# Cross-attention on 8 cores: V's projection moved behind the first score steps, the first K stack cut into pairs, one table load written by hand

## The chip, the cores and the metric

The kernel runs on the 8 cores of one Trainium2 chip. Each core takes one of the 8 batches; the cores exchange nothing. The metric is the device time in microseconds of the slowest core. Before the change it is 58.92 us, the median of 3 runs (58.91 to 58.99).

Engines are named as in the profile: PE is TensorE (PEld its weight loads), ACT is ScalarE, DVE is VectorE, POOL is GpSimd, SP is SyncE, which here only issues DMAs. A q behind a name (SPq, ACTq) means the engine's sequencer.

## The reference, cut to what matters

Attention with 16 heads of 16 dims, 512 queries and 512 keys, then an output projection, a residual and a layer norm. The shapes are x and ctx (8, 512, 256).

```
Q = (x   @ Wq.T + bq)   -> 16 heads of 16
K = (ctx @ Wk.T + bk)   -> 16 heads of 16
V = (ctx @ Wv.T + bv)   -> 16 heads of 16
attn    = softmax(Q K^T / 4)
output  = (attn V) @ W_o.T + b_o
y       = output + x
return (y - mean(y)) / sqrt(var(y) + 1e-5) * ln_gamma + ln_beta
```

## The kernel before

**Tiling.** Everything of a core lies in SBUF. Heads go in 4 groups of 4 (`GROUPS`, `GROUP`), and a group in 2 pairs. Keys are cut into 4 tiles of 128 (`T`). A score step s computes the scores of one pair of heads with one key tile: two matmuls into two PSUM banks, `scores[:, s % 3]`, a ring of three (`RING`). There are 32 steps; steps 0 to 7 belong to group 0, and even steps take the first pair (heads 0 and 1), odd ones the second pair. ACT then takes the exponential of each step's 128x1024 scores (L544), and `attend(n)` on PE multiplies the probabilities of steps 2n and 2n+1 with V (L366). There is no maximum to subtract: the scores are bounded, and a bound is computed beside the work (`find_peaks`, `find_bound`).

**Precision by parts.** Operands are held as a high part (fp32r) and a remainder. ACT writes the high part (`high`, `high_part`), DVE the remainder (`rest`, `rest_part`). For Q and K, the scores matmul adds up three terms (high by high, remainder by high, high by remainder) in one pass, because the terms are stacked along the partitions: row t of every four of `k_stack` and `q_stack` holds term t. These stacks are filled by DMAs inside SBUF (`term(g, t, of_q)`, 128 KB each), three for K and three for Q per group, from SP (`K_BY_SP`, `Q_BY_SP`) and from POOL (`K_BY_POOL`, `Q_BY_POOL`). Term 1 of K is K's remainder; terms 0 and 2 are its high part. The stacks are set to zero before (`stacks_cleared`).

**Order by hand.** All order is written out, with semaphores between engines. SP loads weights, x, ctx, then the bias of V (`v_bias`, 256 KB, the bias twice over), then issues the stacks of group 0, group 1 and so on. ACT: the high parts of x, Q block 0 (Q0), ctx, K block 0 (K0), the second Q weights (`W_Q1`), V's weights (`W_V`), K block 1, Q block 1, then 32 exponentials. DVE: the remainders in a similar order, and `add_v_bias`, which adds V's bias to two key tiles at a time and writes `v_ones`; it signals `v_ready`. PE: warm-up matmuls, projections Q0, K0, K1, the projection of Q block 1 from parts (`project_parts`, L291), `project_v` for key tiles 0 to 2 (L314 to L316, six matmuls a tile), score steps 0 and 1, `project_v(3)`, steps 2 and 3, step 4, `attend(0)`, step 5, step 6, `attend(1)` and so on. `attend(0)` waits for both halves of V (`v_ready` at 2). Step s waits for the exponential of step s - 3.

**The end.** After the last `attend`, DVE normalises the second half of the last group, PE computes four output tiles of 128 rows (L399 to L406), ACT takes their squares with sums (L516), POOL raises the variance to -0.5 (L799), DVE multiplies and adds (L718, L723), and SP stores. The program on ACT has two blocks: the exponentials lie in the first, the squares in `act_rest`. The compiler puts a table load ahead of the first exponential (L526) and one ahead of the first square (L516).

Lines to know: L231 loads, L246 and L252 the stacks from SP, L817 from POOL, L302 projections, L503 and L510 high parts, L569 and L574 remainders, L582 V's bias, L348 scores.

## Time and profile before

| what | value |
|---|---|
| median of 3 runs | 58.92 us |
| the profiled execution | 59.19 us |
| span of its slowest core (core 1) | 57.6 us |
| spans of the 8 cores | 56.2 to 57.6 us |
| mean granted clock of TensorE, by core | 0.982 to 1.000 |
| PE busy | 48.4 us (84%) |
| ACT busy | 39.9 us (69%) |
| DVE busy | 33.7 us (58%) |
| 32 exponentials (L544) | 29.4 us |
| table loads | 2 of 1.283 us each |

All times of rows count from the start of the core's span. The span leaves out 1.6 us that lie around it in the profiled execution. The share of busy time says little here, since the stages have different limits: inputs and projections up to about 18 us, the 32 steps of exponentials up to 47.9 us, and the output behind them. What matters is which wait ends last at the seams between those stages.

### The profile page before, as it was taken

Reading aid. Unit: us, or ns where it says so; the run is one execution under the profiler, and the core shown is the slowest. Engines: PE = TensorE matmul, PEld = TensorE weight load, DVE = VectorE, ACT = ScalarE, POOL = GpSimd, SP = SyncE. Lnnn points to the kernel's source line nnn. Section 1 sums busy time; section 2 is a strip of 40 time slices with the busy share of each in tenths; the row PEclk is TensorE's granted clock in tenths of the full one; section 3 lists DMA queues with packets and bytes.
Section 4 is the critical chain, followed back from the end, with each engine's and each line's share of the span. In section 5 each row is a group of like instructions: output and inputs, shape, how many; then the busy total and the mean of one; then the engine's idle time right before and its main releaser. Section 6 shows DMA issues by size and latency. Waiting matters only on the chain.

```text
span 57.6 us, 1183 instructions; the slowest of 8 cores (56.2 to 57.6 us)
## 1 busy us (share of the span) xinstructions
PE 48.4 (84%) x322; PEld 22.6 (39%) x322; DVE 33.7 (58%) x81; ACT 39.9 (69%) x53; POOL 14.3 (25%) x24
## 2 busy tenths in 40 slices
PE   0499991899899979999999999999999998997000
PEld 0134420445596623232332223223455454994000
DVE  0878932709964498007683019989876373709840
ACT  0903504848512999999999999999999992396100
POOL 2699900303749000000000970000000000009400
PEclk9999999999999999999999999999999999999995
DMA  0495896882899989889994000000000000000162
GB/s 0 124 169 182 208 262 216 314 216 70 191 229 188 282 235 306 274 102 188 284 318 151 26 6 11 0 0 0 0 0 17 0 0 6 0 0 0 36 237 91
DMA packets 3992, 7.11 MB, mean 123 GB/s; under 512 B 656, under 2 KB 1424, under 8 KB 3984
## 3 DMA queue, kind: packets, MB, share of 16 engines
q1 hardware_dynamic: 3568, 5.97, 39.7%
q0 software_dynamic: 416, 1.05, 7.1%
q8 instruction: 3, 0.05, 0.4%
q14 instruction: 5, 0.04, 0.3%
HBM read 3.35 MB, written 0.52 MB: 67 GB/s over the span
## 4 chain that ended last, share of the span: by engine, by line
PE 32%; issue 21%; ACT 20%; DMA 12%; DVE 5%; SPq 3%; POOL 1%; ACTq 0%; DVEq 0%; POOLq 0%
ACT probs L544 16%; DMA cT<-ctx_t 12%; PE pv L366 10%; PE scores L348 10%; PE scores L302 3%; SPq L231 3%; ACT L516 2%; PE pv L314 2%; DVE residual L718 1%; POOL rstd L799 1%; PE pv L315 1%; PE pv L316 1%; ACT k_parts L510 1%; DVE cT_lo L569 1%; PE pv L379 1%
## 5 line engine op out<-in xcount | busy, mean ns | idle before, releaser
L544 ACT ACTIVATE probs<-scores 128x1024 f32<-128x1024 f32 x32 | 29.4, 1200 | 2.3 <-PE scores L348 2.3
L348 PE MATMUL scores<-q_stack,k_stack 64*128 64x512 f32 (+1 forms) x80 | 14.2, 418 | 0.4 <-ACT probs L544 0.4
L366 PE MATMUL pv<-probs,v_ones 128*32 128x512 f32 x96 | 12.8, 605 | 0.0
L348 PEld LDWEIGHTS scores<-q_stack,k_stack 64*128 64x128 f32 x80 | 7.2, 183 | 13.1 <-issue 12.5
L799 POOL TENSOR_TENSOR rstd<-var,minus_half 128x1 f32<-128x1 f32 x4 | 2.1, 548 | 17.8 <-ACT squares L516 17.8
L836 POOL TENSOR_TENSOR residual<-residual,end_rows 128x1024 f32<-128x1024 f32 x1 | 2.4, 2381 | 13.1 <-DMA residual<-x_rows 13.1
L420 PE MATMUL pv<-warm 128*128 128x512 bf16 x8 | 3.6, 627 | 2.3 <-DVE warm L735 2.3
L302 PE MATMUL scores<-cT,qk_w 128*128 128x512 f32 x8 | 3.7, 601 | 1.4 <-DMA cT<-ctx_t 1.4
L379 PE MATMUL pv<-probs,v_ones 128*32 128x256 f32 x64 | 4.3, 384 | 0.2 <-ACT probs L544 0.2
L619 DVE STREAM_TRANSPOSE turned<-pv 128x512 f32<-128x512 f32 (+1 forms) x5 | 3.0, 607 | 2.3 <-PE pv L379 1.8
L684 DVE BATCH_NORM_STATS2 residual_stats<-residual 128x6 f32<-128x256 f32 x4 | 1.4, 415 | 3.4 <-POOL residual L836 3.4
L510 ACT ACTIVATE q_parts<-scores,qk_bias 128x512 fp32r<-128x512 f32 x2 | 1.4, 688 | 2.8 <-PE scores L302 2.1
L817 POOL DMA_DIRECT2D q_stack<-q_parts x4 | 2.1, 533 | 4.5 <-ACT q_parts L510 4.2
L302 PE MATMUL scores<-xT,qk_w 128*128 128x512 f32 x4 | 3.2, 943 | 0.0
L503 ACT CAST xT_hi<-xT 128x512 fp32r<-128x512 f32 x2 | 1.2, 618 | 2.6 <-DMA xT<-x_t 2.6
L302 PEld LDWEIGHTS scores<-cT,qk_w 128*128 128x128 f32 x8 | 1.4, 188 | 3.9 <-issue 3.8
L366 PEld LDWEIGHTS pv<-probs,v_ones 128*32 128x32 f32 x96 | 1.9, 108 | 2.7 <-issue 2.5
L574 DVE SCALAR_TENSOR_TENSOR q_parts<-scores,qk_bias,q_parts 128x512 fp32r<-128x512 f32 x2 | 1.5, 750 | 2.3 <-ACT q_parts L510 2.3
L817 POOL DMA_DIRECT2D k_stack<-k_parts x4 | 2.1, 528 | 2.8 <-ACT k_parts L510 2.8
L516 ACT ACT_TABLE_LOAD x1 | 1.3, 1283 | 2.1 <-PE pv L406 2.1
L314 PE MATMUL pv<-v_w_hi,cT_hi 128*128 128x256 f32 x8 | 2.4, 304 | 0.2 <-DVE v_w_lo L569 0.2
L420 PEld LDWEIGHTS pv<-warm 128*128 128x128 bf16 x8 | 1.0, 138 | 4.0 <-issue 4.0
(92 smaller groups left out, 71.8 us busy)
## 6 DMA issues: line engine op xcount, KB each, us to landing
q_stack<-q_parts SPq DMA_DIRECT2D x8, 128.0 KB, 4.1
k_stack<-k_parts SPq DMA_DIRECT2D x8, 128.0 KB, 4.7
xT<-x_t SPq DMA_DIRECT2D x2, 256.0 KB, 3.9
cT<-ctx_t SPq DMA_DIRECT2D x2, 256.0 KB, 7.3
q_stack<-q_parts POOLq DMA_DIRECT2D x4, 128.0 KB, 4.0
k_stack<-k_parts POOLq DMA_DIRECT2D x4, 128.0 KB, 4.5
residual<-x_rows SPq DMA_DIRECT2D x1, 512.0 KB, 7.7
end_rows<-end_rows_in SPq DMA_DIRECT2D x1, 384.0 KB, 6.8
```

Of the source, the lines that this page charges most:

```text
L302: last = nc.tensor.matmul(qk_bank[n], qk_w[:, n, c], data[:, c], start=c == 0, stop=c == C - 1)
L314: nc.tensor.matmul(bank, cT_hi[:, c, rows], v_w_hi[:, c], start=c == 0, stop=False)
L348: last = nc.tensor.matmul(scores[:, s % RING, bank, col:col + q1 - q0], k_stack[rows_of(head), head // 2, kt * P:(kt + 1) * P], q_stack[ro ...
L366: last = nc.tensor.matmul(pv[LANES * j:LANES * (j + 1), g % 2, :], v_ones[:, kt, GROUP * g + j, :], probs[:, n % PROBS, j, :], start=kt == ...
L379: last = nc.tensor.matmul(context_bank(g, q0, q1)[LANES * j:LANES * (j + 1)], v_ones[:, kt, GROUP * g + j, :], probs[:, n % PROBS, 2 * par ...
L420: nc.tensor.matmul(pv[:, 0, :], warm[:, 0:P], warm[:], start=True, stop=True)
L516: nc.scalar.activation(squares[:, t], y_eps[t], ACT.Square, scale=D ** -0.5, accum_out=var[:, t:t + 1]).then_inc(var_ready, 1)
L544: nc.scalar.activation(probs[:, n % PROBS, 2 * part:2 * part + 2, :], scores[:, s % RING], ACT.Exp, scale=SCORE_SCALE).then_inc(probs_read ...
L619: nc.vector.transpose(turned[:, b0:b1].rearrange("p n r -> p (n r)"), context_bank(g, b0 * LANES, b1 * LANES)).then_inc(pv_copied, 1)
L799: nc.gpsimd.tensor_tensor(rstd[:, t:t + 1], var[:, t:t + 1], minus_half[:], ALU.pow).then_inc(rstd_ready, 1)
L817: pool.dma_start(*term(g, t, of_q)).then_inc(done[g], 16)
L836: nc.gpsimd.tensor_tensor(residual[:], residual[:], o_bias.unsqueeze(1).to_broadcast([P, T, D]), ALU.add).then_inc(bias_added, 1)
```

## The change

Six edits go together.

1. PE's order: `project_v` for key tiles 0, 1, 2 and 3 is no longer ahead of step 0. Tile 0 stands behind step 1, tiles 1 and 2 behind step 2, tile 3 behind step 3.
2. SP's order for group 0: the load of V's bias moves behind the stack of group 0. The K remainder (term 1) is issued in two halves, one for each pair of heads (`term_of_pair`), the second with a semaphore of its own, `second_pair_stacked`, for which step 1 waits.
3. The third K term of group 0 (term 2) is issued by ACT, directly behind K0's high part, and no longer by POOL. POOL's group 1 now waits for `second_pair_stacked` (before: for K0's remainder).
4. V's bias is loaded once (128 KB) and broadcast in `add_v_bias`.
5. DVE writes the remainder of the second half of ctx (`CTX1`) ahead of K0's remainder, no longer behind W_Q1's.
6. ACT's table for Exp is loaded by a hand-written instruction ahead of everything, and the compiler adds none of its own.

```diff
-V_FIRST = 3
+V_BEHIND = {1: (0,), 2: (1, 2), 3: (3,)}
...
+        def term_of_pair(t, pair):
+            rows = slice(pair, GROUP_ROWS, SLOTS)
+            return k_stack[t::ROWS_OF_A_DIM, pair, :].bitcast(F32), k_parts[rows, 0, K_TERMS[t], :].bitcast(F32)
...
+            def stack_first_group():
+                sp.wait_ge(stacks_cleared, 2 * BLOCKS)
+                sp.wait_ge(part_high, Q0 + 1)
+                sp.dma_start(*term(0, 0, True)).then_inc(q_stacked[0], 16)
+                sp.wait_ge(part_rest, Q0 + 1)
+                sp.dma_start(*term(0, 2, True)).then_inc(q_stacked[0], 16)
+                sp.wait_ge(part_high, K0 + 1)
+                sp.dma_start(*term(0, 0, False)).then_inc(k_stacked[0], 16)
+                sp.wait_ge(part_rest, K0 + 1)
+                sp.dma_start(*term_of_pair(1, 0)).then_inc(k_stacked[0], 16)
+                sp.dma_start(*term_of_pair(1, 1)).then_inc(second_pair_stacked, 16)
...
+            stack_first_group()
             load(v_bias[:], v_bias_in.partition_broadcast(P), v_bias_loaded)
-            stack_group(0)
             stack_group(1)
...
-                    pe.wait_ge(k_stacked_pool[g], 16 * len(K_BY_POOL))
+                    if g == 0:
+                        pe.wait_ge(k_stacked_act, 16)
+                    else:
+                        pe.wait_ge(k_stacked_pool[g], 16 * len(K_BY_POOL))
...
+                if s == 1:
+                    pe.wait_ge(second_pair_stacked, 16)
...
-                    for t in range(V_FIRST):
-                        project_v(t)
...
                     for s in range(SPLIT):
                         score(s)
-                        if s == 1:
-                            for t in range(V_FIRST, T):
-                                project_v(t)
+                        for t in V_BEHIND.get(s, ()):
+                            project_v(t)
...
+                    nc.scalar.preload_act_table(ACT.Exp)
                     to_the_rest = act.mark_branch_hint_location()
...
                     high_part(K0)
+                    act.wait_ge(stacks_cleared, 2 * BLOCKS)
+                    act.wait_ge(part_high, K0 + 1)
+                    act.dma_start(*term(0, 2, False)).then_inc(k_stacked_act, 16)
                     high(W_Q1)
...
                     rest(CTX0)
+                    rest(CTX1)
                     rest_part(K0)
                     rest(W_Q1)
-                    rest(CTX1)
                     rest(W_V)
...
-                        pool.wait_ge(part_rest, K0 + 1)
+                        pool.wait_ge(second_pair_stacked, 16)
+                        pool.wait_ge(part_high, K0 + 1)
```

PE's order before, from the last products of key tile 2 of V on: steps 0 and 1 are the four matmuls of rows 2 and 3 (L348).

```order
L316 MATMUL pv<-v_w_lo,cT_hi 128x256
L348 MATMUL scores<-q_stack,k_stack 128x512 [waits k_stacked_0,k_stacked_pool_0,q_stacked_0,q_stacked_pool_0]
L348 MATMUL scores<-q_stack,k_stack 128x512 x3
L314 MATMUL pv<-v_w_hi,cT_hi 128x256
L315 MATMUL pv<-v_w_hi,cT_lo 128x256
L316 MATMUL pv<-v_w_lo,cT_hi 128x256
L314 MATMUL pv<-v_w_hi,cT_hi 128x256
L315 MATMUL pv<-v_w_hi,cT_lo 128x256
L316 MATMUL pv<-v_w_lo,cT_hi 128x256
L348 MATMUL scores<-q_stack,k_stack 128x512 [waits part_rest]
L348 MATMUL scores<-q_stack,k_stack 128x512
```

The same place on PE after the change (scores are L372, V is L333 to L335), from the last product of Q block 1 on.

```order
L310 MATMUL scores<-xT_hi,q_w_lo 128x512
L372 MATMUL scores<-q_stack,k_stack 128x512 [waits k_stacked_0,k_stacked_act,q_stacked_0,q_stacked_pool_0]
L372 MATMUL scores<-q_stack,k_stack 128x512
L372 MATMUL scores<-q_stack,k_stack 128x512 [waits second_pair_stacked]
L372 MATMUL scores<-q_stack,k_stack 128x512
L333 MATMUL pv<-v_w_hi,cT_hi 128x256 [waits ctx0_high,ctx0_rest,ctx1_high,ctx1_rest,w_v_high,w_v_rest]
L334 MATMUL pv<-v_w_hi,cT_lo 128x256
L335 MATMUL pv<-v_w_lo,cT_hi 128x256
L333 MATMUL pv<-v_w_hi,cT_hi 128x256
L334 MATMUL pv<-v_w_hi,cT_lo 128x256
L335 MATMUL pv<-v_w_lo,cT_hi 128x256
L372 MATMUL scores<-q_stack,k_stack 128x512 [waits part_rest]
```

Eighteen matmuls of V that stood ahead of step 0 now stand behind steps 1 and 2, and the six of tile 3 between steps 3 and 4.

And at the step before `attend(0)`, still PE, after the change: the last products of tile 3, step 4, then the first `attend` with its wait for V.

```order
L335 MATMUL pv<-v_w_lo,cT_hi 128x256
L372 MATMUL scores<-q_stack,k_stack 128x512 [waits probs_ready]
L372 MATMUL scores<-q_stack,k_stack 128x512
L390 MATMUL pv<-probs,v_ones 32x512 [waits probs_ready,v_ready]
L390 MATMUL pv<-probs,v_ones 32x512 x3
L372 MATMUL scores<-q_stack,k_stack 128x512 [waits probs_ready]
```

Before the change steps 2, 3 and 4 stood between tile 3 and `attend(0)`; now only step 4 does.

ACT's order before, from the high part of K0 (L510) to that of K1.

```order
L510 ACTIVATE k_parts<-scores,qk_bias 128x512 [waits projected]
L503 CAST q_w_hi<-qk_w 128x256 [waits w_k1_loaded]
L503 CAST v_w_hi<-v_w 128x512 [waits w_v_loaded]
L510 ACTIVATE k_parts<-scores,qk_bias 128x512 [waits projected]
L510 ACTIVATE q_parts<-scores,qk_bias 128x512 [waits projected]
```

And after it.

```order
L531 ACTIVATE k_parts<-scores,qk_bias 128x512 [waits projected]
L557 DMA k_stack<-k_parts 32x2x512 [waits stacks_cleared,part_high]
L524 CAST q_w_hi<-qk_w 128x256 [waits w_k1_loaded]
L524 CAST v_w_hi<-v_w 128x512 [waits w_v_loaded]
L531 ACTIVATE k_parts<-scores,qk_bias 128x512 [waits projected]
L531 ACTIVATE q_parts<-scores,qk_bias 128x512 [waits projected]
```

One DMA issue, which waits for ACT's own result, stands ahead of four instructions that PE and DVE wait for.

## Rows read from the trace of the kernel before

**Rows 1.** The page's first line: span of the profiled core.

```profile
span 57.6 us, 1183 instructions; the slowest of 8 cores (56.2 to 57.6 us)
```

**Rows 2.** Chain of waits, core 1, in order of time: start us, us, what.

```profile
2.93 7.18 DMA cT<-ctx_t
10.10 0.14 issue
...
31.17 0.85 PE scores L348 x4
...
46.47 1.40 ACT probs L544
```

**Rows 3.** Timeline of ACT, core 1, 0 to 26: start, us, what [idle before].

```profile
12.88 0.39 ACT L503 CAST q_w_hi<-qk_w 128x256 fp32r<-128x256 f32 x1
...
15.39 0.69 ACT L510 ACTIVATE q_parts<-scores,qk_bias 128x512 fp32r<-128x512 f32 x1 [0.69 <-PE scores L291]
18.42 8.36 ACT L544 ACTIVATE probs<-scores 128x1024 f32<-128x1024 f32 x9 [2.34 <-PE scores L348]
```

**Rows 4.** Timeline of PE, core 1, 0 to 26 us.

```profile
13.63 0.75 PE L291 MATMUL scores<-xT_hi,q_w_hi 128*128 128x512 f32 x2
...
15.52 0.35 PE L314 MATMUL pv<-v_w_hi,cT_hi 128*128 128x256 f32 x1 [0.22 <-DVE v_w_lo L569]
...
17.82 0.73 PE L348 MATMUL scores<-q_stack,k_stack 64*128 64x512 f32 x4
18.49 0.39 PE L314 MATMUL pv<-v_w_hi,cT_hi 128*128 128x256 f32 x1
...
19.39 0.73 PE L348 MATMUL scores<-q_stack,k_stack 64*128 64x512 f32 x4
20.51 0.49 PE L348 MATMUL scores<-q_stack,k_stack 64*128 64x512 f32 x2 [0.38 <-ACT probs L544]
20.93 1.06 PE L366 MATMUL pv<-probs,v_ones 128*32 128x512 f32 x8
21.93 0.91 PE L348 MATMUL scores<-q_stack,k_stack 64*128 64x512 f32 x4
```

**Rows 5.** Timeline of SP's queue, core 1, 0 to 26 us.

```profile
13.06 1.38 SPq L252 DMA_DIRECT2D k_stack<-k_parts  x2
```

**Rows 6.** The same in two narrow windows, to part issues that are merged.

```profile
13.90 0.53 SPq L252 DMA_DIRECT2D k_stack<-k_parts  x1
...
16.58 2.25 SPq L252 DMA_DIRECT2D k_stack<-k_parts  x1
```

**Rows 7.** Timeline of POOL, core 1, 0 to 26 us: the third K term.

```profile
13.54 0.53 POOL L817 DMA_DIRECT2D k_stack<-k_parts  x1 [2.76 <-ACT k_parts L510]
```

**Rows 8.** Issues to landing (last number), windows at 13.0, 13.6, 14.2, 18.0 us.

```profile
k_stack<-k_parts SPq DMA_DIRECT2D x1, 128.0 KB, 2.3
...
k_stack<-k_parts POOLq DMA_DIRECT2D x1, 128.0 KB, 3.1
...
k_stack<-k_parts SPq DMA_DIRECT2D x1, 128.0 KB, 3.0
...
k_stack<-k_parts SPq DMA_DIRECT2D x1, 128.0 KB, 6.5
```

**Rows 9.** Timeline of DVE, core 1: V's second half gets its bias.

```profile
19.57 0.69 DVE L582 TENSOR_TENSOR v_ones<-pv,v_bias 128x512 f32<-128x512 f32 x1 [1.46 <-PE pv L316]
```

**Rows 10.** Timeline of ACT, window at 23.2 us: the exponential of step 5.

```profile
22.96 1.07 ACT L544 ACTIVATE probs<-scores 128x1024 f32<-128x1024 f32 x1
```

**Rows 11.** Timeline of ACT, core 1, 44 us to the end.

```profile
49.95 1.28 ACT L516 ACT_TABLE_LOAD   x1 [2.09 <-PE pv L406]
...
53.01 0.39 ACT L516 ACTIVATE squares<-scores 128x257 f32<-128x257 f32 x1 [0.54 <-PE scores L406]
```

**Rows 12.** The last of POOL, same stretch.

```profile
53.62 0.55 POOL L799 TENSOR_TENSOR rstd<-var,minus_half 128x1 f32<-128x1 f32 x1 [0.16 <-ACT squares L516]
```

**Rows 13.** Timeline of DVE, 44 us to the end: the last result tile.

```profile
55.04 0.48 DVE L723 SCALAR_TENSOR_TENSOR result<-residual,rstd,end_rows 128x256 f32<-128x256 f32 x1 [0.17 <-DVE residual L718]
```

More of the change, by code:

```diff
@@ L92, in cross_attention @@
         qk_bias = sb("qk_bias", [P, 4])
-        v_bias = sb("v_bias", [P, 2 * D])
+        v_bias = sb("v_bias", [P, D])
         end_rows = sb("end_rows", [P, 3, D])
@@ L166, in cross_attention @@
             for n in ("k_stacked", "k_stacked_pool", "q_stacked", "q_stacked_pool")]
+        k_stacked_act, second_pair_stacked = sem("k_stacked_act"), sem("second_pair_stacked")
         v_ready = sem("v_ready")
@@ L231, in load @@
                 sp.dma_start(dst, src).then_inc(done, 16)
+            def stack_first_group():
[9 more added lines that the diff above has]
+                sp.dma_start(*term_of_pair(1, 1)).then_inc(second_pair_stacked, 16)
             def stack_group(g):
                 b = g // BLOCKS
-                if g == 0:
-                    sp.wait_ge(stacks_cleared, 2 * BLOCKS)
                 if g == BLOCKS:
@@ L582, in add_v_bias @@
                 nc.vector.tensor_tensor(
-                    v_ones[:, 2 * half:2 * half + 2, :, 0:DK].rearrange("p t h d -> p (t h) d"),
-                    pv[:, half].rearrange("p (h d) -> p h d", d=DK),
-                    v_bias[:].rearrange("p (h d) -> p h d", d=DK), ALU.add).then_inc(v_ready, 1)
+                    v_ones[:, 2 * half:2 * half + 2, :, 0:DK],
+                    pv[:, half].rearrange("p (t h d) -> p t h d", t=2, d=DK),
+                    v_bias[:].rearrange("p (h d) -> p h d", d=DK).unsqueeze(1).to_broadcast([P, 2, HEADS, DK]),
+                    ALU.add).then_inc(v_ready, 1)
             def find_peaks():
@@ L809, in stack_group @@
                 for terms, n, of_q, done in ((Q_BY_POOL, (Q0, Q1)[b], True, q_stacked_pool),
-                                             (K_BY_POOL, (K0, K1)[b], False, k_stacked_pool)):
-                    if g % BLOCKS == 0:
+                                             (() if g == 0 else K_BY_POOL, (K0, K1)[b], False, k_stacked_pool)):
+                    if g % BLOCKS == 0 and terms:
                         pool.wait_ge(part_high, n + 1)
                     elif g == 1 and of_q:
-                        pool.wait_ge(part_rest, K0 + 1)
+                        pool.wait_ge(second_pair_stacked, 16)
+                        pool.wait_ge(part_high, K0 + 1)
                     for t in terms:
@@ L860, in build @@
             given("w_qk0", (2, P, C, P)), given("w_kq1", (P, 2, C, P)), given("w_v", (P, C, D)), given("w_o", (P, C * D + P + PAIRS)),
-            given("qk_bias_in", (P, 4)), given("v_bias_in", (2 * D,)), given("end_rows_in", (3 * D,))]
+            given("qk_bias_in", (P, 4)), given("v_bias_in", (D,)), given("end_rows_in", (3 * D,))]
     cross_attention(nc, *args, nc.dram_tensor("out", (S, D), F32, kind="ExternalOutput").ap())
@@ L893 @@
     shared = {"w_qk0": w_qk[0:2], "w_kq1": w_qk[2:].transpose(1, 0, 2, 3), "w_v": rows_in(w[2 * D:].T), "w_o": np.concatenate([w_o.reshape(P, C * D), consts], axis=1), "qk_bias_in": qk_bias,
-              "v_bias_in": np.concatenate([bias[2 * D:], bias[2 * D:]]),
+              "v_bias_in": bias[2 * D:],
               "end_rows_in": np.concatenate([np.asarray(a) for a in (L0_xattn_b_o, L0_xattn_ln_gamma,
```

## The prediction, made before the changed kernel ran

> **What bounds the kernel now.** I read the page first for the span of the slowest core, 57.6 us on core 1 [rows 1], then the chain of waits. Three stretches stand in it. Up to about 18 us it is the load of ctx, which lands at 2.93 + 7.18 = 10.1 us, the projections behind it, and V. Then 32 exponentials follow without a gap: the first starts at 18.42 after 2.34 us of idle time, the last at 46.47 [rows 2, 3], (46.47 - 18.42) / 31 = 0.905 us apart. Last comes the output. The chain puts much of the middle on PE (still at 31.17 us), although ACT never idles there [rows 2]: the two engines run almost level. So the third thing to read is the lead of PE over ACT. Step 5 is the place to look, because it stands behind `attend(0)`: PE starts its scores at 21.93 [rows 4]. From step 0 I know how long scores need until ACT starts on them: 18.42 - 17.82 = 0.60 us [rows 3, 4]. Step 5 could thus start on ACT at 22.53, and starts at 22.96 [rows 10]. The lead is 0.43 us, no more. Whatever PE has to do between steps 0 and 5 beyond 0.43 us stalls ACT, and from then on ACT has no slack to win it back: it shifts the end.
>
> **The change at the end of the kernel.** The second table load, 1.28 us at 49.95, disappears: the squares can start at 49.95 [rows 11]. It does not pay 1.28. The square of the fourth tile starts at 53.01 after 0.54 us of idle time, released by PE [rows 11], load or no load. Behind it the power runs from 53.62 to 54.17 [rows 12]. Today the last result starts at 55.04 [rows 13] since DVE is behind with four tiles that all came late. Without the load DVE has done three tiles by then, and the last one starts 0.09 us behind the power, at 54.26. Saved: 55.04 - 54.26 = **0.78 us**. What is late next is PE's fourth output tile. The first table load moves ahead of a wait for data that takes longer anyway: nothing.
>
> **The change at the start: what step 0 waits for.** V's three tiles lie between 15.52 and 17.82 [rows 4], 2.3 us. With them gone, PE is free for step 0 at about 15.2 (the six products from 13.63 on are 0.23 to 0.35 apart), and the stack decides. Its K terms landed at 13.06 + 2.3 = 15.4, 13.54 + 3.1 = 16.6 and 13.90 + 3.0 = 16.9 [rows 5 to 8]. So moving V alone can gain 17.82 - 17.0 = 0.8 us for step 0. In the new kernel the high part is issued as before; ACT issues the third term at about 13.06 instead of POOL at 13.54; SP issues the remainder of the first pair at 13.90 and of the second pair 0.53 later, at 14.43 [rows 6]. The bytes are the same, 384 KB, and the three landings show them arriving 0.6 to 0.75 us per 128 KB when they compete. From 15.4 on that gives the third term at 16.0 to 16.1, the first pair at 16.4, the second pair at 16.8. Bounds for the second pair, for which I have no row at 64 KB: 14.43 + 3.0 = 17.4 if it takes as long as today's third term; 16.4 if half the size saves 0.3 us of the shortest landing, 2.3. I take 16.8, between them and on the count of bytes. A landing reaches PE 0.14 us later [rows 2]. Step 0 then starts at 16.55 (before: 17.82), and step 1, which needs the second pair, at **16.94**.
>
> **What ACT's DMA costs.** SP's issue of such a term takes 0.53 us [rows 6], and ACT must first see its own result land. The high part of W_Q1 moves from 12.88 to about 13.06 + 0.53 + 0.05 = 13.64. PE's products for Q block 1 move with it, from 13.63 [rows 4] to 13.64 + 0.39 + 0.14 = 14.17, by 0.54; PE is free at 15.75 instead of 15.2, still ahead of 16.55: hidden by the wait for the stack, and 0.5 us dearer if that wait is ever gone. Q block 1's high part moves from 15.39 [rows 3] to 15.93; DVE's remainder behind it ends near 17.5, ahead of step 2, which waits for it and cannot start before 18.1. Behind ACT's issue are also V's weights and K block 1: needed late. The remainder of CTX1 moves into a gap of DVE ahead of K0's high part: nothing.
>
> **What V costs where it now stands.** From two steps at 17.82 and tile 3 at 18.49, a step costs PE 0.33; from 18.49 to 19.39, a tile between steps costs 0.90; a second tile directly behind, six matmuls 0.12 apart, 0.72 [rows 4]. From step 1 on: step 1 0.33, tile 0 0.90, step 2 0.33, tiles 1 and 2 1.62, step 3 0.33, tile 3 0.90. Step 4 starts 4.41 us after step 1. A wait is added in effect, though not in the code: `attend(0)` needs tile 3 with its bias. Today DVE starts that addition at 19.57, 0.18 after step 2 has started behind tile 3, and takes 0.69 [rows 9]; steps 2 to 4 on PE cover it. Now only step 4 does: `attend(0)` starts 0.18 + 0.69 + 0.15 = 1.02 after step 4. Queued behind it is step 5, and ACT waits for that. The bias, issued at about 14.96 by SP, lands near 18.0 if it takes the 3.0 us of its neighbours [rows 8], ahead of V's first addition near 19.6; it is hidden by tiles 0 and 1 on PE. `attend(0)` takes 1.00 (20.93 to 21.93) [rows 4], and the scores of step 5 are on ACT 0.60 later.
>
> **The sum at step 5.** 16.94 + 4.41 + 1.02 + 1.00 + 0.60 = **23.97 us**, against 22.96 [rows 10]: +1.01. ACT starts 1.27 us earlier on step 0 and idles before steps 3 and 5 for more than that. Behind step 5 the pace is level again and nothing is won back. With the end: +1.01 - 0.78 = **+0.23 us**. On the profiled execution this is a span of 57.8 and 59.4 in all; on the median, which lies 0.27 below that execution, 58.92 + 0.23 = **59.15 us**. By the bounds of the second pair (16.4 and 17.4) the sum goes from 58.75 to 59.75. Even with step 0 waiting for nothing at all (PE free at 15.75, step 1 at 16.08) step 5 would come 0.15 later than today: the change moves work that PE, not ACT, is short of, and only PE's idle time can pay for it.
>
> **The later group.** Group 1's last K piece took 2.25 us to issue and 6.5 to land, at 16.58 + 6.5 = 23.1 [rows 6, 8]; step 8 wants it at 24.1 today and about 25.5 now. SP reaches it some 1.1 us later, behind one issue more and the bias, but POOL's DMAs, which shared the engines with it, start later too (they wait for the second pair, 16.8). I put nothing down for it; its upper bound is 1.1 us late, which 25.5 still covers.
>
> **Rivals.** (1) *The stack is early.* The half-size pieces land by 16.55, so step 1 starts before 16.7 and the loss at step 5 is under 0.78. Price: down to -0.6 us (step 0 bound by PE alone), 58.3; more likely 58.7. The point from which it decides is a landing of the second pair 2.1 us after its issue. For it: the lone term took 2.3 at twice the size, and the bias no longer runs ahead of the stacks. Against it: three others are under way, and those took 3.0. The same rival takes in an earlier landing of ctx on the slow cores, for which I see no reason, as the bias is queued behind ctx.
> (2) *Two issues at one moment share a unit.* SP and ACT issue at 13.06 together. If one waits for the other, ACT is held to 14.1, the pieces of the remainder go out at 14.1 and 14.65, and step 1 starts 0.2 to 0.5 later: 59.35 to 59.65. Against it: POOL's issue at 13.54 and SP's at 13.90 overlap and both take 0.53 [rows 6, 7], but POOL's is of another kind in the page's list of queues. The Trainium skill, "DMA: Bandwidth & Descriptors", section "Queues, rings and completion order", says that SP and ACT each own a row of rings but no descriptor generator of their own, which speaks for this rival; no row here has both issuing.
> (3) *V's bias is late.* With the 6.5 us of the slowest K piece [rows 8] it lands at 21.5; both additions then end near 22.9, 0.7 behind the 22.2 of the sum: 59.8. Less likely, since that piece went out into full queues; a late stack of group 1 would cost on the same side.
> (4) *The load stays*, the squares being reloaded for: 0.78 us dearer, 59.93. The order of the changed kernel shows one load on ACT alone.
>
> **How the numbers follow.** Forecast 0.50, rival (1) 0.23, (2) 0.17, (3) 0.07, (4) 0.03. A measurement can tell 0.2%, 0.12 us, from no change. Of the forecast's 0.50, 0.33 lies above 59.04, 0.15 within 0.12 and 0.02 below; rival (1) is faster but for 0.02; the others slower. Slower 0.60, same 0.17, faster 0.23. The range takes most of (1) and (2): 58.5 to 59.75.
>
> **What would show it.** In the profile after: no table load behind the exponentials, and the last result 0.09 us behind the power. Step 0 at about 16.5 on core 1, step 1 at 16.9. Idle time of ACT before the exponentials of steps 3 (about 0.8 us) and 5 (about 1.4 us), none later. `attend(0)` released by DVE's V addition, about 1.0 us behind step 4. ACT's q_w_hi 0.7 us later. I am wrong if ACT shows no gap between the first exponentials, if step 1 starts before 16.6, or if V's tiles take less than 0.9 us between steps.

## The result and the profile after

The changed kernel takes 59.82 us (median of 20 runs, 58.98 to 61.59); the kernel before, run beside it, takes 59.19 us (20 runs). The ratio is **1.0101**, with a 95% interval from 1.0064 to 1.0138: it is 1.0% slower, about 0.6 us. Forecast were +0.23 us. The direction is right, the size is less than half of what was measured. Of the 0.67 us between the forecast of 59.15 and 59.82, 0.27 lie in the kernel before itself, which took 58.92 when the forecast was made and 59.19 here.

In some executions of every kernel a few cores show a lower granted clock and the time is some per cent longer: the medians here are over all executions, the ratios over those without it.

The profiled execution took 59.59 us, 0.40 more than the one before. That understates the loss, because ctx landed 0.29 us earlier in it: 2.92 + 6.89 = 9.81 us, against 10.10 [rows 2]. So from here on **marks** count from the end of K0's high part on ACT, behind which all that differs starts. Before, that end is 12.29 + 0.69 = 12.98 us on core 1. First the ACT timeline of the kernel before (one row not shown above), then that of the changed kernel on core 5, its slowest (span 58.0 us): start, us, what [idle before].

```profile
12.29 0.69 ACT L510 ACTIVATE k_parts<-scores,qk_bias 128x512 fp32r<-128x512 f32 x1 [0.82 <-PE scores L302]
```

```profile
11.99 0.69 ACT L531 ACTIVATE k_parts<-scores,qk_bias 128x512 fp32r<-128x512 f32 x1 [0.83 <-PE scores L321]
12.76 0.60 ACTq L557 DMA_DIRECT2D k_stack<-k_parts  x1
13.46 0.41 ACT L524 CAST q_w_hi<-qk_w 128x256 fp32r<-128x256 f32 x1 [0.78 <-ACT k_parts L531]
...
17.05 2.86 ACT L569 ACTIVATE probs<-scores 128x1024 f32<-128x1024 f32 x3 [0.45 <-PE scores L372]
20.77 1.03 ACT L569 ACTIVATE probs<-scores 128x1024 f32<-128x1024 f32 x1 [0.86 <-PE scores L372]
22.10 1.02 ACT L569 ACTIVATE probs<-scores 128x1024 f32<-128x1024 f32 x1 [0.31 <-PE scores L372]
24.11 2.86 ACT L569 ACTIVATE probs<-scores 128x1024 f32<-128x1024 f32 x3 [0.98 <-PE scores L372]
```

Where one row of nine exponentials stood [rows 3], there are now four, with 0.86 us of idle time ahead of step 3's, 0.31 ahead of step 4's and 0.98 ahead of step 5's, all released by PE's scores. ACT starts on step 0 at mark 17.05 - 12.68 = 4.37 (before 18.42 - 12.98 = 5.44), and on step 5 at 24.11 - 12.68 = 11.43 (before 22.96 - 12.98 = 9.98): 1.07 earlier at step 0, **1.45 later at step 5**. No idle time follows, and nothing is won back. The four cores that end last in the changed kernel (0, 3, 5 and 7) agree within 0.04 us on both marks; on the other four, where K0's high part is ready about 1 us earlier, step 0 starts 0.1 to 0.5 later by marks, and they still end earlier.

PE's timeline in the same stretch tells who is short. The rows left out are V's matmuls, 0.12 us apart (0.19 to 0.23 between the first two of a block).

```profile
14.22 0.69 PE L310 MATMUL scores<-xT_hi,q_w_hi 128*128 128x512 f32 x2 [0.61 <-ACT q_w_hi L524]
...
16.46 0.73 PE L372 MATMUL scores<-q_stack,k_stack 64*128 64x512 f32 x4 [0.64 <-DMA k_stack<-k_parts]
17.24 0.35 PE L333 MATMUL pv<-v_w_hi,cT_hi 128*128 128x256 f32 x1
...
18.12 0.50 PE L372 MATMUL scores<-q_stack,k_stack 64*128 64x512 f32 x2
18.54 0.39 PE L333 MATMUL pv<-v_w_hi,cT_hi 128*128 128x256 f32 x1
...
20.17 0.49 PE L372 MATMUL scores<-q_stack,k_stack 64*128 64x512 f32 x2
20.60 0.39 PE L333 MATMUL pv<-v_w_hi,cT_hi 128*128 128x256 f32 x1
...
21.51 0.49 PE L372 MATMUL scores<-q_stack,k_stack 64*128 64x512 f32 x2
22.52 1.07 PE L390 MATMUL pv<-probs,v_ones 128*32 128x512 f32 x8 [0.52 <-DVE v_ones L607]
23.52 0.73 PE L372 MATMUL scores<-q_stack,k_stack 64*128 64x512 f32 x4
```

PE idles 0.64 us ahead of step 0 and 0.52 ahead of `attend(0)`; in between it never waits. Step 1 starts at 16.76, within the row of four. The starts give the steps of the sum: step 1 to V 17.24 - 16.76 = 0.48, tile 0 18.12 - 17.24 = 0.88, step 2 to V 18.54 - 18.12 = 0.42, step 3 to V 20.60 - 20.17 = 0.43, tiles 1 and 2 20.17 - 18.54 = 1.63, tile 3 0.91, step 4 to `attend(0)` 1.01, `attend(0)` 1.00.

How the stack came in: SP's queue, then the last number of each issue, us to landing, in windows at 12.7 and 14.7 us.

```profile
12.76 0.53 SPq L249 DMA_DIRECT2D k_stack<-k_parts  x1
13.61 0.48 SPq L251 DMA_DIRECT2D k_stack<-k_parts  x1
14.14 0.57 SPq L252 DMA_DIRECT2D k_stack<-k_parts  x1
```

```profile
k_stack<-k_parts ACTq DMA_DIRECT2D x1, 128.0 KB, 3.0
k_stack<-k_parts SPq DMA_DIRECT2D x1, 128.0 KB, 2.4
...
v_bias<-v_bias_in SPq DMA_DIRECT2D x1, 128.0 KB, 3.6
k_stack<-k_parts SPq DMA_DIRECT2D x1, 64.0 KB, 2.2
```

And the chain of waits between K0's remainder and steps 0 and 1: start, us, what.

```profile
13.61 2.40 DMA k_stack<-k_parts
16.00 0.45 issue
16.46 0.73 PE scores L372 x4
```

The first pair lands at 16.00, and step 0 starts 0.45 us later. Before, 0.14 us lay between ctx's landing and PE [rows 2], and that is what the sum took. What fills the rest is seen in the waits, which PE's weight-load queue takes in turn. First the source lines of step 0's four, then the two lines of V's six (count, duration in ns, first and last start; the first start of each of the four is group 0's):

```profile
L348 PEldq EVENT_SEMAPHORE  x4: 51/51/51, 16.0 to 39.1; - x4
L350 PEldq EVENT_SEMAPHORE  x1: 51/51/51, 16.1 to 16.1; - x1
L353 PEldq EVENT_SEMAPHORE  x4: 51/51/51, 16.2 to 39.4; - x4
L354 PEldq EVENT_SEMAPHORE  x4: 51/51/51, 16.4 to 39.5; - x4
```

```profile
L330 PEldq EVENT_SEMAPHORE  x3: 51/51/51, 16.6 to 17.0; - x3
```

```profile
L331 PEldq EVENT_SEMAPHORE  x3: 51/51/51, 16.7 to 17.1; - x3
```

V's six waits, all long met, start from 16.60 to 17.13: 0.106 us each. Step 0's four start at 16.03, 16.14, 16.24 and 16.35. In the source the one for the first pair stands first, so the other three are taken behind its landing: 3 x 0.106 = 0.32, and that is what lies between 0.45 and 0.14.

At the end: POOL's last power, DVE's last result.

```profile
54.81 0.55 POOL L825 TENSOR_TENSOR rstd<-var,minus_half 128x1 f32<-128x1 f32 x1 [0.45 <-ACT squares L537]
```

```profile
55.46 0.48 DVE L749 SCALAR_TENSOR_TENSOR result<-residual,rstd,end_rows 128x256 f32<-128x256 f32 x1 [0.18 <-POOL rstd L825]
```

No table load is left behind the exponentials, and the last result stands 55.46 - 54.81 - 0.55 = 0.10 behind the power. It starts at mark 42.78, before at 55.04 - 12.98 = 42.06 [rows 13]: **+0.72**.

### The profile page after: what moved, and what is told of

It is laid out like the page before. It is cut to its first block, busy times and chain, and to the rows that moved or that the text cites. A ratio compares the mean times of both kernels' runs of the same rounds, so it can differ in the third digit from the quotient of the medians.

```text
span 58.0 us, 1186 instructions; the slowest of 8 cores (56.8 to 58.0 us)
## 1 busy us (share of the span) xinstructions
PE 48.0 (83%) x322; PEld 22.1 (38%) x322; DVE 35.6 (61%) x81; ACT 39.3 (68%) x52; POOL 13.8 (24%) x23
## 3 DMA queue, kind: packets, MB, share of 16 engines
HBM read 3.22 MB, written 0.52 MB: 64 GB/s over the span
## 4 chain that ended last, share of the span: by engine, by line
PE 52%; DMA 16%; issue 10%; ACT 9%; DVE 3%; SPq 3%; ACTq 1%; POOL 1%; DVEq 0%; POOLq 0%
PE pv L390 17%; PE scores L372 16%; DMA cT<-ctx_t 12%; ACT probs L569 7%; DMA k_stack<-k_parts 4%; PE scores L321 3%; SPq L238 3%; PE pv L333 3%; PE scores L430 2%; PE scores L423 2%; PE pv L335 2%; PE pv L334 2%; DVE k_parts L599 1%; DVE v_ones L607 1%; ACT k_parts L531 1%
## 5 line engine op out<-in xcount | busy, mean ns | idle before, releaser
L372 PE MATMUL scores<-q_stack,k_stack 64*128 64x512 f32 (+1 forms) x80 | 14.0, 415 | 0.6 <-DMA k_stack<-k_parts 0.6
L372 PEld LDWEIGHTS scores<-q_stack,k_stack 64*128 64x128 f32 x80 | 7.0, 184 | 13.1 <-issue 12.5
L656 DVE TENSOR_TENSOR context<-turned,recip 128x256 f32<-128x256 f32 (+1 forms) x5 | 3.5, 699 | 0.5
L607 DVE TENSOR_TENSOR v_ones<-pv,v_bias 128x512 f32<-128x512 f32 x2 | 1.4, 692 | 3.5 <-PE pv L335 3.5
L390 PEld LDWEIGHTS pv<-probs,v_ones 128*32 128x32 f32 x96 | 1.9, 108 | 3.5 <-issue 3.3
L333 PE MATMUL pv<-v_w_hi,cT_hi 128*128 128x256 f32 x8 | 2.5, 318 | 0.1
L403 PEld LDWEIGHTS pv<-probs,v_ones 128*32 128x32 f32 x64 | 1.8, 108 | 1.8 <-issue 1.0
L321 PE MATMUL scores<-xT,qk_w 128*128 128x512 f32 x4 | 2.4, 720 | 0.0
```

Of the source, the lines that this page charges most:

```text
L321: last = nc.tensor.matmul(qk_bank[n], qk_w[:, n, c], data[:, c], start=c == 0, stop=c == C - 1)
L333: nc.tensor.matmul(bank, cT_hi[:, c, rows], v_w_hi[:, c], start=c == 0, stop=False)
L372: last = nc.tensor.matmul(scores[:, s % RING, bank, col:col + q1 - q0], k_stack[rows_of(head), head // 2, kt * P:(kt + 1) * P], q_stack[ro ...
L390: last = nc.tensor.matmul(pv[LANES * j:LANES * (j + 1), g % 2, :], v_ones[:, kt, GROUP * g + j, :], probs[:, n % PROBS, j, :], start=kt == ...
L403: last = nc.tensor.matmul(context_bank(g, q0, q1)[LANES * j:LANES * (j + 1)], v_ones[:, kt, GROUP * g + j, :], probs[:, n % PROBS, 2 * par ...
L656: nc.vector.tensor_tensor(context[:, b0:b1, r:r + DK], turned[:, b0:b1, 0:DK], recip[:, b0:b1].unsqueeze(2).to_broadcast([P, b1 - b0, DK]) ...
```

## The experiments

Ten more kernels ran, one of them twice. The table gives the marks of one core each, the one whose rows are shown or the slowest at full clock, and the ratio to the kernel before. In one sitting, that of the runs "last wait last" to "two ahead, full", the kernel before took 60.49 us itself and no ratio is given; these four are read by marks.

| kernel | core | step 0 | step 1 | step 4 | exp. of step 5 | last result | median us | ratio |
|---|---|---|---|---|---|---|---|---|
| before | 1 | 4.84 | 5.18 | 7.53 | 9.98 | 42.06 | 59.19 | |
| after | 5 | 3.78 | 4.08 | 8.83 | 11.43 | 42.78 | 59.82 | 1.0101 |
| table only | 3 | 4.85 | 5.18 | 7.53 | 9.99 | 41.30 | 58.61 | 0.9822 |
| V behind only | 7 | 4.30 | 4.61 | 9.26 | 11.88 | 43.91 | 64.29 | 1.084 |
| after, V ahead | 1 | 5.26 | 5.60 | 7.94 | 10.40 | 41.72 | 59.09 | 0.9951 |
| after, V in twos | 3 | 3.80 | 4.11 | 8.46 | 11.07 | 42.41 | 59.84 | 1.0047 |
| after, last wait last | 4 | 3.50 | 3.90 | 8.82 | 11.43 | 42.77 | 59.59 | |
| after, third term on POOL | 7 | 4.78 | 5.09 | 9.82 | 12.44 | 43.71 | 63.76 | |
| two ahead, table | 1 | 4.33 | 4.63 | 7.18 | 9.95 | 41.28 | 59.67 | |
| two ahead, full | 7 | 4.06 | 4.37 | 6.91 | 9.68 | 40.96 | 59.77 | |
| after, V's waits early | 4 | 3.49 | 3.82 | 8.53 | 11.14 | 42.50 | 59.45 | 1.007 |
| two ahead, spread | 4 | 4.06 | 4.36 | 7.30 | 9.58 | 40.83 | 57.78 | 0.9769 |
| table only, again | 7 | 4.86 | 5.19 | 7.55 | 10.00 | 41.31 | 58.57 | 0.9837 |

**Table only: the end by itself.**

```diff
+                    nc.scalar.preload_act_table(ACT.Exp)
                     to_the_rest = act.mark_branch_hint_location()
```

> The kernel before with the hand-written table load alone. Times are counted from the end of K0's high part on ACT. Theory (end: only PE's fourth output tile is late next): the exponential of step 5 stays at 9.98, the last result comes 0.77 us earlier (41.3 instead of 42.06), the time falls by 0.75 to 0.8 us, 1.3%. Rival (the whole load counts): 1.28 us. Rival (the gain needs the new start): nothing.

Measured: 0.9822 (0.9744 to 0.99), the second time 0.9837 (0.9759 to 0.9915). On core 3 the exponentials stand where they stood, and the last result moves from 42.06 to 41.30, by 0.76. (On cores 0, 1 and 7 of this run the products for Q block 1 already start 0.8 to 1.0 later, and the marks behind them are 0.6 to 0.9 later; the second run has all but two cores where core 3 is.) The forecast term was 0.78, though the load is 1.28 us long. In ACT's timeline of core 3 the first square follows the exponentials behind 2.10 us of waiting for PE, and nothing of ACT's own is in the gap:

```profile
48.67 0.39 ACT L516 ACTIVATE squares<-pv 128x257 f32<-128x257 f32 x1 [2.10 <-PE pv L406]
```

Of the two rivals, the whole load of 1.28 us and nothing at all, neither holds. This one edit is the whole gain of the change. What the other five cost together is 42.78 - 41.30 = 1.48.

**V behind only: the order on the kernel before.**

```diff
-V_FIRST = 3
+V_BEHIND = {1: (0,), 2: (1, 2), 3: (3,)}
```

> The kernel before with V's four tiles behind steps 1, 2 and 3 and nothing else. Theory (PE's chain sets step 5, and V behind the steps lengthens it): step 0 near 4.35, 0.45 behind the landing of the K remainder at 3.90; step 4 then 4.74 behind step 1; the exponential of step 5 near 12.0, 2.1 us later than before, and the time 2.0 us longer. Rival (the loss of the change came from its new DMA order): step 5 within 0.3 us of 9.98 and the time within 0.3 us.

Measured: 1.084 (1.0759 to 1.092), 4.9 us where 2.0 were expected. On core 7, whose clock is undisturbed, step 5's exponential is 11.88 - 9.98 = 1.90 late, as expected. What was not expected is seen in PE's timeline of core 5, and in its busy time by stretch (us, busy time and count of PE, PEld, DVE, ACT, POOL, then the granted clock):

```profile
17.23 0.73 PE L348 MATMUL scores<-q_stack,k_stack 64*128 64x512 f32 x4 [2.03 <-DMA k_stack<-k_parts]
```

```profile
17.50:25.00 7.50, 7.50 (x32) 5.75 (x29) 0.69 (x1) 3.99 (x4) 1.12 (x3) 0.54 0.87 245
25.00:30.00 5.00, 4.49 (x36) 1.37 (x35) 3.22 (x6) 3.33 (x4) 0.00 (x0) 1.00 0.84 224
```

With V gone, PE idles 2.03 us ahead of step 0. Then the granted clock is 0.54 between 17.5 and 25.0 us, nearly all of it at the lower of the two levels, 1.2 GHz, and V's matmuls lie there 0.21 instead of 0.12 apart. The last result of that core starts at mark 46.86, against 43.91 on core 7. On three more cores (2, 3 and 6) the clock fell behind 2.00 to 2.07 us of idle time, for a shorter time, and the last result comes at 45.37 to 45.44. Cores 0, 4 and 7 idled 2.00 to 2.19 us and kept 1.00 up to 40 us. (On core 1 it had fallen earlier, ahead of K0's end, and stayed at 1.00 behind 1.71 us of idle time at this place.) So the idle time alone doesn't decide. The four that fell had also idled 0.48 to 1.48 us ahead of K0's projection, the three others at most 0.25; but core 3 of the run with the third term on POOL fell without any idle time there, so what decides stays open. In the changed kernel PE idles 1.74 us ahead of K0's projection on core 5, then only 0.61 and 0.64 us, and its clock stays at 1.00.

**After, with V ahead again: the stack's edits and the table.**

```diff
-V_BEHIND = {1: (0,), 2: (1, 2), 3: (3,)}
+V_FIRST, V_BEHIND = 3, {1: (3,)}
...
+                    for t in range(V_FIRST):
+                        project_v(t)
```

> The changed kernel with V where it was (tiles 0 to 2 ahead of step 0, tile 3 behind step 1). Theory: PE is free for V at 3.05, step 0 at 5.4, the exponential of step 5 at 10.5 (set by ACT's own pace from step 0 on), 0.5 later than before because ACT's DMA issue holds up the projection from parts; with the end's 0.77 the time is 0.25 us under before and 1.0 us under the changed kernel. Rival (new DMA order is to blame): the time stays at the changed kernel's, 0.6 us above before.

Measured: 0.9951 (0.9917 to 0.9984), as expected. The rival, by which the new DMA order is to blame for the whole loss, falls. The kernel beats both before and after, but not the table alone: its last result is 41.72 - 41.30 = 0.42 later. With V ahead nothing waits for the stack, and what ACT's DMA costs is no longer hidden behind that wait. ACT's timeline and PE's, core 1:

```profile
13.29 0.61 ACTq L559 DMA_DIRECT2D k_stack<-k_parts  x1
14.01 0.40 ACT L526 CAST q_w_hi<-qk_w 128x256 fp32r<-128x256 f32 x1 [0.79 <-ACT k_parts L533]
```

```profile
14.77 0.70 PE L310 MATMUL scores<-xT_hi,q_w_hi 128*128 128x512 f32 x2 [0.62 <-ACT q_w_hi L526]
```

The issue holds ACT for 0.61, and 14.77 - 14.41 = 0.36 lie between q_w_hi's end and PE, where the forecast put 0.14: the wait for q_w_hi is the first of three there, and PE takes two more behind it. The kernel before has the same three and the same 0.36, from 12.88 + 0.39 to 13.63 [rows 3, 4]. The products for Q block 1 start at mark 1.55, before at 0.65: 0.90 later, forecast 0.54. V starts only 3.01 - 2.54 = 0.47 later, since PE had waited for DVE's remainders before, 0.22 us ahead of V alone [rows 4], and no longer does.

The two runs and the two kernels make a square. Step 5's exponential, with V ahead: 9.98 without the stack's edits, 10.40 with them (+0.42). With V behind: 11.88 without, 11.43 with (-0.45). Each edit's sign hangs on the other.

**V in twos: is it the lone step that is dear?**

```diff
-V_BEHIND = {1: (0,), 2: (1, 2), 3: (3,)}
+V_BEHIND = {1: (0, 1), 3: (2, 3)}
```

> The changed kernel with V's tiles in two blocks, 0 and 1 behind step 1, 2 and 3 behind step 3. Theory (a lone step between two V blocks costs PE 0.43 us, two steps in a row 0.67, each change between V and scores costs about 0.2 us beyond the columns): step 4 starts 4.24 behind step 1 instead of 4.74, the exponential of step 5 at 10.9 instead of 11.44, the time 0.5 us under the changed kernel. Rival (it is the total of V's columns alone): step 4 still 4.6 to 4.7 behind step 1.

Measured: 1.0047 (1.0001 to 1.0092). Step 1 to step 4 takes 8.46 - 4.11 = 4.35 (after: 4.75; expected 4.24, by the rival 4.6 to 4.7). The PE rows of core 3:

```profile
19.41 0.73 PE L372 MATMUL scores<-q_stack,k_stack 64*128 64x512 f32 x4
20.07 0.39 PE L333 MATMUL pv<-v_w_hi,cT_hi 128*128 128x256 f32 x1
```

Two steps together take 20.07 - 19.41 = 0.66, 0.33 each as in the forecast; a lone one in front of V takes 0.42 to 0.43. Of the 0.40 saved, 0.42 + 0.43 - 0.66 = 0.19 lie in steps 2 and 3, and 0.20 in V, which takes 1.59 + 1.63 = 3.22 in two blocks instead of 3.42 in three. What is measured is a price for switching between scores and V: fewer switches, less loss. The last result is 0.37 earlier than in the changed kernel, of 0.5 expected; the intervals of the two ratios overlap.

**Last wait last: the order of PE's four waits.**

```diff
-                    pe.wait_ge(k_stacked[g], 16 * len(K_BY_SP))
...
                     pe.wait_ge(q_stacked_pool[g], 16 * len(Q_BY_POOL))
...
+                    pe.wait_ge(k_stacked[g], 16 * len(K_BY_SP))
```

> The changed kernel with the four waits ahead of step 0 in another order on PE: K's remainder, which lands last, is waited for last and not first. Counted from the end of K0's high part. Theory (PE works off its waits one by one, 0.106 us each, so three met ones behind the late one cost 0.3 us): step 0 at 3.47 instead of 3.79; step 1 at 3.8 instead of 4.09, 0.14 behind the second pair; the exponential of step 5 at 11.15 instead of 11.44; the time 0.3 us under the changed kernel. Rival (0.45 us is what a landing takes to reach PE here): no shift.

Measured: step 0 starts at 3.50, 0.28 earlier, but step 5 stays at 11.43. The chain on core 4:

```profile
15.59 0.14 issue
15.73 0.89 PE scores L372 x4
16.62 0.16 issue
16.78 0.36 PE pv L333
```

The 0.45 behind the landing is now 0.14: the reading of the waits holds, and the rival, that a landing takes 0.45 to reach PE here, falls. But step 1 now waits for the second pair, and V's six waits stand behind that wait. They take until 16.72, where in the changed kernel they lay under the four matmuls of steps 0 and 1. V starts at mark 4.56 in both. The gain at step 0 is lost again in the next waits in line.

**V's waits early: the order of waits of the run above, with V's six waits ahead of step 0.**

```diff
                     project_parts()
+                    for n in (CTX0, CTX1, W_V):
+                        pe.wait_ge(high_ready[n], 1)
+                        pe.wait_ge(rest_ready[n], 1)
...
-                if t == 0:
-                    for n in (CTX0, CTX1, W_V):
-                        pe.wait_ge(high_ready[n], 1)
-                        pe.wait_ge(rest_ready[n], 1)
```

> The changed kernel with PE's four waits for the stack in the order in which they are met, as in the run with the last wait last, and with V's six waits moved from key tile 0 to the place ahead of step 0. All times count from the end of K0's high part on ACT. In the changed kernel, and with the last wait last, V's first matmul starts at 4.56: the six waits stand behind step 1's own wait and PE's weight-load queue passes one in 0.106 us, so 7 x 0.106 lie between the second pair's landing (3.8 on the run with the last wait last) and V. If that queue is what makes a step ahead of V dearer than its forecast of 0.33 us, V now starts 0.25 to 0.3 behind step 1, at about 4.15, step 4 at 8.4 instead of 8.8, the exponential of step 5 at 11.0 instead of 11.4, the last result at 42.4 instead of 42.8. Rival: the gap between step 1 and V is the change from 64-row score matmuls to 128-row ones of V, and the waits lie under it; then V starts 0.4 to 0.47 behind step 1 as before and step 5 stays at 11.4 (all that changes is 0.1 or less).

Measured: 1.007 (1.0033 to 1.0107), step 5 at 11.14 and the last result at 42.50: 0.28 earlier than after, of 0.4 expected. PE on core 4:

```profile
16.16 0.81 PE L368 MATMUL scores<-q_stack,k_stack 64*128 64x512 f32 x4 [0.34 <-DMA k_stack<-k_parts]
16.90 0.39 PE L329 MATMUL pv<-v_w_hi,cT_hi 128*128 128x256 f32 x1
...
17.81 0.49 PE L368 MATMUL scores<-q_stack,k_stack 64*128 64x512 f32 x2
18.23 0.39 PE L329 MATMUL pv<-v_w_hi,cT_hi 128*128 128x256 f32 x1
```

Step 1's first matmul starts at 16.48 (mark 3.82), so V stands 0.42 behind it, and V behind step 2 stands 18.23 - 17.81 = 0.42 behind too. Both theories are right in part. The waits put V 0.48 behind step 1 in the changed kernel and 0.65 with the last wait last; freed of them it is 0.42, not the 0.25 to 0.3 that I expected. What makes up the 0.42 is not shown. In the run with V behind only, step 1 follows step 0 with no wait between them, the six waits lie under these four matmuls, and V stands only 0.35 behind step 1 (core 7: 4.61 to 4.96). So 0.42 goes with a step that stands alone, as steps 2 and 3 do, and as step 1 does behind the wait for its own half of the stack.

**The third term back on POOL.** Cut to the two lines that leave ACT; POOL issues it again, and PE waits for POOL's.

```diff
-                    act.wait_ge(part_high, K0 + 1)
-                    act.dma_start(*term(0, 2, False)).then_inc(k_stacked_act, 16)
```

> The changed kernel with the third K term of group 0 issued by POOL as before, so ACT issues no DMA. Theory: the projection from parts starts at 0.65 instead of 1.55, but that was hidden; step 0 waits for the third term until 4.0 instead of 3.79, step 5's exponential comes at 11.6, time 0.2 us above the changed kernel. PE then idles 1.7 us ahead of step 0 instead of 0.6, and where the granted clock falls to 0.5 behind that idle time, as on five cores of the run with V behind the steps alone, the time rises by 1.5 us or more. Rival (ACT's issue is what delays the start): step 5 earlier, time at least 0.3 us under the changed kernel.

Measured on core 1, the slowest: step 0 starts at mark 4.17, 0.39 later than after, since the first pair takes 2.79 us to land beside POOL's piece instead of 2.40. That is the smaller part. PE idles 1.68 us ahead of step 0, and the granted clock falls as with V behind only. PE's timeline and the clock by stretch:

```profile
16.46 0.81 PE L369 MATMUL scores<-q_stack,k_stack 64*128 64x512 f32 x4 [1.68 <-DMA k_stack<-k_parts]
```

```profile
17.00:20.00 3.00, 3.00 (x14) 2.12 (x12) 0.00 (x0) 2.42 (x3) 2.93 (x6) 0.56 1.02 241
```

On that core the clock was below 1.00 already ahead of step 0, so this run can't tell what the issue on ACT is worth by itself. On core 7, at 1.00 up to 40 us though PE had idled 2.46 us ahead of step 0, step 0 comes at 4.78 (the pair lands 3.2 us behind its issue there) and step 5 at 12.44, 1.0 later than after. The rival expected step 5 earlier; no core shows that.

**Two tiles ahead, two behind step 1.** First the kernel before with the table load and `V_FIRST = 2`; then also with ctx's remainder early and the waits in the order in which they are met ("full").

```diff
-V_FIRST = 3
+V_FIRST = 2
```

> The kernel before with the hand-written table load and two tiles of V ahead of step 0 instead of three, the other two behind step 1. Theory (PE should do just as much V ahead as fits before the stack lands at 3.90): step 0 at 4.35 instead of 4.84, the exponential of step 5 at 9.5, set by ACT's pace from step 0, last result 1.25 us earlier than before; time 1.2 to 1.3 us under before (2.1%). Rival (any V behind the steps costs what it gains): 0.77 us under before, as with the table load alone.

> As the kernel with two tiles ahead and the hand-written load, and in addition the remainder of the second half of ctx early on DVE and the waits ahead of each group's first step in the order in which they are met. Theory: V starts at 2.25 instead of 2.55, step 0 at 4.05, the exponential of step 5 at 9.2, time 1.5 us under before (2.6%). Next late would be group 1's stack (lands at 10.15, wanted at 10.4) and W_o (lands at 11.2, wanted at 11.7): if one of them is later, up to 0.5 us less.

Measured: 41.28 and 40.96 for the last result, that is 0.02 and 0.34 earlier than with the table alone, less than expected of both: the first came out as its rival had it. ACT on core 7 of the second one:

```profile
17.37 1.94 ACT L545 ACTIVATE probs<-scores 128x1024 f32<-128x1024 f32 x2 [1.57 <-PE scores L348]
19.66 6.52 ACT L545 ACTIVATE probs<-scores 128x1024 f32<-128x1024 f32 x7 [0.35 <-PE scores L348]
```

ACT idles ahead of step 2, for which PE is late: two tiles lie behind step 1, and step 2 starts 1.97 after it (mark 6.34). In the second run cores 2 and 3 had a granted clock of 0.81 from 13.6 us on, and core 2 set the time of the profiled execution (59.55, a span of 58.0); the marks are of one of the other six, whose spans are 54.5 to 56.4 us.

**Two tiles ahead, one behind step 1, one behind step 2.** All else is as in "full".

```diff
-                        if s == 1:
-                            for t in range(V_FIRST, T):
-                                project_v(t)
+                        if s in (1, 2):
+                            project_v(V_FIRST + s - 1)
```

> The kernel before with one table load, CTX1's remainder early, the waits in order and key tiles 0 and 1 ahead of step 0, as in the run of that name, but with tile 2 behind step 1 and tile 3 behind step 2, instead of both behind step 1. From the end of K0's high part: with both behind step 1, step 0 starts at 4.04, step 2 at 6.33, and ACT gets step 2 at 6.93 where it could have taken it at 6.45; that 0.5 us of idle time is all that keeps step 5's exponential at 9.66. Spread, step 2 starts at 5.3, step 3 at 6.4, step 4 at 7.0, attend(0) at 7.4 (the bias of the second half ends near 7.25), step 5 at 8.4; ACT then never waits, and step 5's exponential starts at 4.64 + 5 x 0.905 = 9.2, the last result at 40.5 (before 42.06: -1.56). Rival: PE has no more to give behind step 5 (it runs level with ACT), and the gain of 0.45 over both-behind-step-1 shrinks to 0.1 or less by the last exponential: the last result at 40.9. Rival 2: attend(0) waits for the bias until 8 and step 5's exponential stays near 9.7.

> The kernel before with the table load alone, again, as a measure for the spread version on the same chip. From the end of K0's high part: the last result at 41.3, the exponential of step 5 at 9.98. The spread version should be 0.8 us faster than this one, and this one 0.77 us faster than the kernel before.

Measured: **0.9769** (0.972 to 0.9818), beside 0.9837 for the table only: 0.0068 x 59.35 = 0.40 us between them, and by the marks 41.31 - 40.83 = 0.48. (The medians, 57.78 and 58.57, lie further apart, since they are over all executions.) It has the lowest ratio of this study, with a caution: the intervals of the two overlap, so that it beats the table alone is not shown by the times. ACT's row merges nine exponentials, with gaps of under 0.1 us, but step 5's comes at 9.58, not 9.2. Its rival 2 tells why. ACT, DVE and PE of core 4:

```profile
17.78 8.69 ACT L544 ACTIVATE probs<-scores 128x1024 f32<-128x1024 f32 x9 [1.55 <-PE scores L348]
```

```profile
20.26 0.69 DVE L582 TENSOR_TENSOR v_ones<-pv,v_bias 128x512 f32<-128x512 f32 x1 [2.45 <-PE pv L316]
```

```profile
21.09 1.06 PE L366 MATMUL pv<-probs,v_ones 128*32 128x512 f32 x8 [0.28 <-DVE v_ones L582]
```

`attend(0)` waits for V's second half again, 0.28 us: 20.26 + 0.69 + 0.14 = 21.09. The tiles end later than expected, since step 1 with tile 2 takes PE 1.27 and step 2 with tile 3 takes 1.33, where the expectation had about 0.95 and 1.1. Over both tiles behind step 1, spreading gained 0.13 at the end, not 0.45.

## Why the prediction was right and wrong

The working by its own steps, in marks (the forecast's times less 12.98):

| step of the sum | forecast | measured | off |
|---|---|---|---|
| first pair lands | 3.42 | 3.32 | -0.10 |
| landing to PE | 0.14 | 0.45 | +0.31 |
| second pair lands | 3.82 | 3.66 | -0.16 |
| step 1 starts | 3.96 | 4.08 | +0.12 |
| step 1 to step 4 | 4.41 | 4.75 | +0.34 |
| step 4 to `attend(0)` | 1.02 | 1.01 | -0.01 |
| `attend(0)` | 1.00 | 1.00 | 0 |
| step 5 to ACT | 0.60 | 0.59 | -0.01 |
| saved at the end | 0.78 | 0.77 | +0.01 |

**What held.** The mechanism in the main: PE, not ACT, is short of time between steps 0 and 5, and a tile that stands there is paid at step 5. The gaps of ACT came where they were put, with one more of 0.31 ahead of step 4; `attend(0)` is released by DVE's V addition 1.01 behind step 4; nothing is won back later. The end came out at 0.77 of 0.78. V's bias landed at 14.76 + 3.6 = 18.4, ahead of its first use (rival 3 fell), and the load is gone (rival 4 fell).

**The step that failed** is "what V costs where it now stands": 4.41, measured 4.75. The sum took 0.33 for each of three steps that stand alone ahead of V. The 0.33 is half of two steps in a row [rows 4]. A lone step ahead of other work had a row of its own there: step 4 starts at 20.51 and `attend(0)` at 20.93, 0.42. With 0.42 and 0.43 for steps 2 and 3, and 0.48 for step 1, behind which V's six waits stand, the three terms give 1.33 instead of 0.99: the whole 0.34. The tiles themselves came as forecast, 0.88 + 1.63 + 0.91 = 3.42. V in twos bears it out: two steps in a row take 0.66, and less is lost. V's waits early shows that the waits are 0.06 of it at step 1, not the rest.

**The second step that failed** is hidden in step 1's 0.12. Both pairs landed earlier than forecast, the second at 3.66, on the way to the 3.57 (16.55 us) that rival 1 asked for, but short of it. But the 0.14 from a landing to PE holds for the last of several waits, and the first pair's stood first of four: 0.45. The two errors nearly cancel in the time of step 1, and that is luck. Without the second, step 1 starts earlier (3.82 and 3.90 on the two runs with the waits in order), yet only with V's waits moved too does it reach step 5. In the changed kernel the stack's early landing was given back inside PE's queue of waits.

**Rival 2**, SP and ACT sharing a unit when they issue at one moment: both issued at 12.76, and took 0.53 and 0.60. ACT was held 0.07 longer than SP, not 0.5, and the pieces of the remainder left on time; the rival falls. SP and ACT have no descriptor generator of their own, as the Trainium skill states in "DMA: Bandwidth & Descriptors", section "Queues, rings and completion order"; the trace shows a wait of 0.07 us at most where the rival needed 0.5. What ACT's DMA did cost, 0.90 at the products for Q block 1 where 0.54 was put down, stayed hidden behind the stack, as forecast. The 0.54 did not follow from its own rows: q_w_hi was to move by 13.64 - 12.88 = 0.76, and the products with it; q_w_hi moved by 0.88. The run with V ahead shows the cover gone: 0.42 at the end.

**The sum again.** 0.12 and 0.34, less 0.02 in the terms behind, make step 5 later than forecast by 0.44. With 0.04 more until the end of the last exponential and 0.01 less saved at the end, the loss is 0.72 in the profiled execution instead of 0.23. The range, 58.5 to 59.75, ended just below the measured median: it took its width from the landing, which it met, and none from the term for V, which it took as known.

## What to carry to other kernels

Work moved off the start of a critical stretch is not gone: count the time that the engine itself lacks until the next seam (here PE up to step 5), and if the other engine can't win it back, only idle time of the first one can pay. When a single instruction group is costed from a row in which two stand together, look for a row where it stands alone in front of other work. Put waits that are met early ahead of the one that is met last, here shown on PE, and take a cheap edit by itself first: here one line was a gain of 0.76 us, and the six together a loss.

## What the runs showed of the hardware that I had not expected

- PE's weight-load queue takes one semaphore wait after another, 0.106 us each even when all are met; three of them behind the wait that is met last are 0.32 us, and six are 0.64 if no running matmul covers them.
- A DMA issue by ACT held ACT for 0.60 to 0.62 us, and its next operation started 0.78 to 0.79 us behind the end of the one before.
- With V behind only, the granted clock of PE fell behind 2.00 to 2.07 us of idle time on four cores of eight. On the worst it was 0.54 on average over 7.5 us and cost 46.86 - 43.91 = 2.95 us, on the three others about 1.5 us. Three cores with the same idle time, and one with 2.46 us in the run with the third term on POOL, kept 1.00, and so did the changed kernel with 0.64 us. A change that makes PE wait may cost far more than the wait.
- Two halves of 64 KB landed 2.4 and 2.2 us behind their issue, with two pieces of 128 KB at 2.4 and 3.0 beside them: half the size did not halve it.
